# Layer-1 linear attention: value projection after the context product, next transposes after the mixture product, normalising three chunks ahead, bias inside the mixture

## Time and profile before

| | us |
|---|---|
| median of 3 runs | 2877.11 |
| lowest and highest run | 2875.28, 2880.65 |
| the profiled execution's own time | 2888.25 |
| its span in the trace | 2886.4 |
| TensorE busy / VectorE busy / ScalarE busy in that span | 2232.8 / 1739.1 / 1091.7 |

### The profile page before, as it was taken

The page is one execution under the profiler, slowest core; times in us unless marked ns, Lnnn a source line. Parts: engine busy times, 40 slices in busy tenths (PEclk is TensorE's granted clock), DMA queues, the critical chain, the costliest instruction groups (busy, mean ns, idle before and its releaser), DMA issues. The chain is left out here.

```text
span 2886.4 us, 46647 instructions
## 1 busy us (share of the span) xinstructions
PE 2232.8 (77%) x13745; PEld 1698.1 (59%) x13746; DVE 1739.1 (60%) x4327; ACT 1091.7 (38%) x2700; POOL 832.6 (29%) x757
## 2 busy tenths in 40 slices
PE   4978958867377731575999951775999899989999
PEld 3874548857365720464666630664888555547887
DVE  5557965563477358841355568824556678755555
ACT  1653316541044100353544412452333266653332
POOL 2544525437403740475000010773000122200000
PEclk9998969965597556797999985997999899989999
DMA  4120001156605676356122254553000324310000
GB/s 155 38 62 4 1 32 42 42 212 135 169 1 189 144 201 104 69 120 151 45 60 50 54 152 68 107 121 87 1 0 0 87 62 100 90 22 5 7 7 12
DMA packets 283976, 217.01 MB, mean 75 GB/s; under 512 B 103140, under 2 KB 254481, under 8 KB 280753
## 3 DMA queue, kind: packets, MB, share of 16 engines
q1 hardware_dynamic: 249648, 181.06, 23.1%
q0 software_dynamic: 34176, 34.09, 7.2%
HBM read 148.95 MB, written 65.17 MB: 74 GB/s over the span
## 5 line engine op out<-in xcount | busy, mean ns | idle before, releaser
L162 POOL TENSOR_TENSOR fields<-ln_t,power 128x4 f32<-128x4 f32 x96 | 98.0, 1050 | 381.7 <-DVE ln_t L155 381.6
L3368 DVE TENSOR_REDUCE s_mx<-s_sa 128x2 f32<-128x512 f32 x256 | 166.2, 685 | 50.8 <-PE s_sa L3518 49.5
L3448 ACT ACTIVATE s_e<-s_sc 128x512 f32<-128x512 f32 x256 | 149.4, 600 | 98.2 <-PE s_sc L3537 96.1
L3114 PE MATMUL s_z<-s_t,s_mix_h 128*128 128x256 f32 x768 | 171.3, 379 | 0.0
L2019 POOL DMA_INDIRECT acc_dram<-s_yo,s_to_i x96 | 152.6, 1590 | 47.3 <-issue 27.4
L2007 POOL DMA_INDIRECT s_xg<-rows_dram,s_from_i x96 | 94.5, 985 | 223.4 <-DVE s_to_i L2140 195.3
L3114 PEld LDWEIGHTS s_z<-s_t,s_mix_h 128*128 128x128 f32 x768 | 145.9, 190 | 20.6 <-issue 1.0
L2324 PE MATMUL s_hu<-s_xgt,s_w 128*128 128x128 f32 x768 | 119.3, 302 | 9.0 <-issue 8.1
L191 PE MATMUL s_tp<-ident,xn 128*128 128x128 f32 x192 | 39.8, 344 | 108.6 <-DVE xn L181 106.9
L573 DVE SCALAR_TENSOR_TENSOR s_hs<-s_ha,s_b,s_sg 128x128 f32<-128x128 f32 x312 | 87.8, 344 | 51.7 <-issue 28.2
L3164 PE MATMUL s_z<-xnt,s_wt_w 128*128 128x512 f32 x256 | 117.4, 613 | 1.5 <-ACT xnt L197 1.5
(11 more groups left out here) (549 smaller groups left out, 6014.9 us busy)
## 6 DMA issues: line engine op xcount, KB each, us to landing
s_w<-in_L_ffn_W_dram SPq DMA_DIRECT2D x96, 256.0 KB
s_share<-share_dram SPq DMA_DIRECT2D x32, 512.0 KB, 6.0
acc_dram<-s_zero SPq DMA_DIRECT2D x24, 512.0 KB, 6.1
acc_dram<-fields SPq DMA_DIRECT2D x4, 2048.0 KB, 11.6
fields<-acc_dram SPq DMA_DIRECT2D x16, 512.0 KB, 6.0
table_dram<-s_table_rows SPq DMA_DIRECT2D x2, 3136.0 KB, 9.2
s_wg<-in_L_ffn_w_gate_dram SPq DMA_DIRECT2D x64, 96.0 KB
s_wu<-in_L_ffn_w_up_dram SPq DMA_DIRECT2D x64, 96.0 KB
```

What stands on the lines that cost most here:

```text
L162: pool.tensor_tensor(core.rstd[:, tiles], core.ln_t[:, 2, tiles], core.power[:, 0:CT], ALU.pow).then_inc(s.scale_ready.sem, 1)
L3114: last = pe.matmul(bank(n)[:, o, :], weights[:, f, o * P:(o + 1) * P], src[:, f, :], start=f == 0, stop=f == HALF - 1)
L3368: dve.tensor_reduce(mx[:, i, t, 2 * pairs:2 * pairs + 2], sa[:, n % 2, :, :], AX.X, ALU.max).then_inc(max_done.sem, 1)
L3448: act.activation(e[:, n % RING, :, :], sc[:, n % 2, :, :], ACT.Exp).then_inc(exp_done.sem, 1)
```

```diff
--- before.py
+++ after.py
@@ -1663,12 +1663,14 @@
 
         @block.vector
         def _(dve):
-            def maxima(c, u):
+            def maxima(c):
                 dve.wait_ge(projected.sem, projected.past(3 * c))
                 dve.tensor_reduce(kmax[:, :], kp[:, :, :].rearrange("p (b t) n -> p b (t n)", b=BATCHES), AX.X, ALU.max,
                                   negate=True).then_inc(max_ready.sem, 1)
                 dve.wait_ge(projected.sem, projected.past(3 * c + 1))
                 dve.tensor_reduce(qmax[:, :], qp[:, :, :], AX.X, ALU.max, negate=True).then_inc(max_ready.sem, 1)
+
+            def keep_v(c, u):
                 dve.wait_ge(projected.sem, projected.past(3 * c + 2))
                 dve.tensor_copy(vs[:, u, :, :], vp[:, :, :]).then_inc(v_kept.sem, 1)
 
@@ -1682,26 +1684,27 @@
             ln_scales_dve(dve, core, s)
             ln_dve(dve, core, s, 0, 0)
             ln_dve(dve, core, s, 1, 1)
-            maxima(0, 0)
+            maxima(0)
+            keep_v(0, 0)
+            ln_dve(dve, core, s, 2, 0)
             invert(0, 0)
             dve.wait_ge(w_loaded.sem, 80)
 
-            def body(c, u, ahead=2):
+            def body(c, u, ahead=3):
                 if ahead > 0:
-                    maxima(c + 1, 1 - u)
+                    maxima(c + 1)
                 dve.wait_ge(ctx_done.sem, ctx_done.past(c))
                 dve.tensor_copy(ctxt[:, :, :], cm[:, 0, :, :]).then_inc(ctx_kept.sem, 1)
+                if ahead > 0:
+                    keep_v(c + 1, 1 - u)
                 dve.wait_ge(mix_done.sem, mix_done.past(c))
                 for b in range(BATCHES):
-                    last = dve.tensor_scalar(mix[:, b, :], cm[:, 1, b, :], ksum[:, u, b:b + 1], None, ALU.mult)
+                    last = dve.scalar_tensor_tensor(mix[:, b, :], cm[:, 1, b, :], ksum[:, u, b:b + 1], bias[:, :], ALU.mult, ALU.add)
                 last.then_inc(mix_kept.sem, 1)
+                if ahead > 2:
+                    ln_dve(dve, core, s, c + 3, 1 - u)
                 if ahead > 0:
                     invert(c + 1, 1 - u)
-                if ahead > 1:
-                    ln_dve(dve, core, s, c + 2, u)
-                xs = rows(core.x, c * CT, CT)
-                dve.tensor_tensor(xs, xs, bias[:, :].unsqueeze(1).to_broadcast([P, CT, P]), ALU.add)
-                dve.drain()
                 dve.wait_ge(y_done.sem, y_done.past(c))
                 for j in range(CT):
                     xj = core.x[:, bass.ds(c * CT + j, 1), :]
@@ -1710,9 +1713,9 @@
                 dve.drain()
                 new_sums_dve(dve, core, c)
 
-            each_pair(dve, 0, CHUNKS - 2, body)
-            body(CHUNKS - 2, 0, 1)
-            body(CHUNKS - 1, 1, 0)
+            each_pair(dve, 0, CHUNKS - 4, body)
+            for c in range(CHUNKS - 4, CHUNKS):
+                body(c, c % 2, CHUNKS - 1 - c)
 
         @block.scalar
         def _(act):
@@ -1760,6 +1763,8 @@
                     last = pe.matmul(qp[:, j, :], core.xnt[:, u, j * P:(j + 1) * P], wm["Wq"][:, :],
                                      start=True, stop=True)
                 last.then_inc(projected.sem, 1)
+
+            def project_v(c, u):
                 pe.wait_ge(v_kept.sem, v_kept.past(c - 1))
                 pe.wait_ge(x_added.sem, x_added.past(c - 2))
                 for j in range(CT):
@@ -1770,6 +1775,7 @@
             ln_pe(pe, core, s, 0, 0)
             pe.wait_ge(w_loaded.sem, 80)
             project(0, 0)
+            project_v(0, 0)
             ln_pe(pe, core, s, 1, 1)
 
             def body(c, u, ahead=2):
@@ -1791,10 +1797,14 @@
                         j = b * (N // P) + t
                         last = pe.matmul(cm[:, 0, b, :], vs[:, u, j, :], kn[:, j, :], start=t == 0, stop=t == N // P - 1)
                 last.then_inc(ctx_done.sem, 1)
+                if ahead > 0:
+                    project_v(c + 1, 1 - u)
                 pe.wait_ge(ctx_kept.sem, ctx_kept.past(c))
                 for b in range(BATCHES):
                     last = pe.matmul(cm[:, 1, b, :], ctxt[:, b, :], wm["Wo"][:, :], start=True, stop=True)
                 last.then_inc(mix_done.sem, 1)
+                if ahead > 1:
+                    ln_pe(pe, core, s, c + 2, u)
                 pe.wait_ge(mix_kept.sem, mix_kept.past(c))
                 pe.wait_ge(turn_kept.sem, turn_kept.past(2 * c + 1))
                 if ahead > 0:
@@ -1802,8 +1812,6 @@
                 for j in range(CT):
                     last = pe.matmul(vp[:, j, :], qt[:, j, :], mix[:, j // (N // P), :], start=True, stop=True)
                 last.then_inc(y_done.sem, 1)
-                if ahead > 1:
-                    ln_pe(pe, core, s, c + 2, u)
 
             each_pair(pe, 0, CHUNKS - 2, body)
             body(CHUNKS - 2, 0, 1)
```

## The result

| us | before | after |
|---|---|---|
| median of 20 runs each | 2880.67 | 2872.11 |
| lowest and highest | 2875.28, 2890.55 | 2864.89, 2881.01 |
| span of the profiled execution | 2886.4 | 2877.4 |
| the changed stage in that span | 81.32 | 68.05 |
| start of the last product, one chunk to the next | 8.98 (mean of six) | 6.87 (each of six) |

The ratio is 0.9968, with a 95% interval of 0.9959 to 0.9977: 8.6 us between the medians, 6.6 to 11.8 us by the interval. A stage is measured here from the first VectorE operation of its normalisation to that of the next stage.

What follows compares the result with a forecast made beforehand. The alternation of TensorE and VectorE was taken to bound the changed stage, with neither engine full. Filling three TensorE waits would cut a chunk from 9.02 to 7.4 us, 1.6 x 7 = 11 us, giving 2866 us, range 2861 to 2873.

Steps and rivals of the forecast that it cites:

- The waits are filled: Layer-1 attention: TensorE's waits for context copy (0.52 us), scaled mixture (0.78) and normalised rows (0.62), 1.92 a chunk, all go.
- A chunk of 7.4 us: Changed stage: a chunk falls from 9.02 us to 7.4, both engines needing near 7.1 and still waiting now and then.
- Six chunks, one more for the two at the end: Changed stage: 1.6 us saved in six full chunks and about one more for the two at the end, 11 us.
- the extra normalising: Ahead of the stage's loop: lies beside TensorE's first projections and costs at most its own 1.2 us.
- VectorE near its limit with the bias gone: Changed stage: bias addition (0.68 us) goes, leaving VectorE 6.4 us of work a chunk, about 7 with drains and hand-overs.
- Nothing in later stages changes, so the gain reaches the end: Later stages change only their start, so the 11 us should reach the end: 2866 us.
- a forecast gain of 11 us: Whole kernel: 1.6 us a chunk times 7, won in the changed stage.
- the 2866 forecast: Whole kernel: predicted time of 2866 us, range 2861 to 2873, after the 11 us gain.
- The way to the other side: Later stretch: the stage's shift changes its granted clock; 72 us at 0.7 not 0.9 gives back 20 us, 2886; slower 0.06.

## Why the prediction was right in direction and range, and where its sum was off

**The main cause.** The kernel became 8.6 us faster because its layer-1 attention became 13.3 us shorter, 81.32 to 68.05: TensorE there has work of the next chunk to do where it stood while VectorE copied the context, scaled the mixture and normalised the next rows. A chunk fell from 8.98 to 6.87 us. For the stage this is shown by undoing parts: with the bias put back where it was, the new order alone gave a stage of 70.29 us, 11.0 of the 13.3 us. With only the value projection put back ahead of the context product it took 72.44, with only the transposes put back behind the last product 71.73. That 8.6 of the 13.3 us reach the end is measured; what took the rest is open, as said below.

**The waits are filled: right, except for one.** The forecast was that all three waits of TensorE, 0.52, 0.78 and 0.62 us a chunk, would be filled. The waits for the context copy and for the normalised rows are gone; the latter went with the earlier normalising, as the transposes showed no wait when they alone were put back in their old place. Of the one for the scaled mixture 0.42 us is left. From the mixture product by way of VectorE's scaling to the last product it takes 1.46 us, hardly less than the 1.49 before, and the transposes fill 0.44 of it. That VectorE now also copies the values in between matters little: with that copy back ahead of the context copy it was 1.42.

**A chunk of 7.4 us: too long, 6.87 measured.** This is the step that was mis-sized. TensorE's need was taken as 9.02 - 1.92 = 7.1 us, with the idle times that the timeline shows ahead of its entries, and 0.3 us were added for waits that remain. But an entry's shown end lies behind the start of what follows: eight matmuls show 1.06 us, and the next work starts 0.89 after their start. So the idle time shown is shorter than what the wait costs. The three lines are from before, after and after:

```profile
820.44 1.06 PE L1792 MATMUL s_cm<-s_kn,s_vs 128*128 128x128 f32 x8
...
819.60 1.06 PE L1771 MATMUL s_vp<-s_w_Wv,xnt 128*128 128x128 f32 x8
...
816.09 0.60 PE L1784 MATMUL s_ktp<-ident,s_ke 128*128 128x128 f32 x4
```

From start to start, in us:

| from | before | the same work with no wait behind it (after) | the wait cost | shown as |
|---|---|---|---|---|
| context product to mixture product | 1.57 (820.44 to 822.01) | 0.89 (818.71 to 819.60) | 0.68 | 0.52 |
| mixture product to last product | 1.49 (822.01 to 823.50) | 0.44 (820.50 to 820.94) | 1.05 | 0.78 |
| last product to transposes | 1.78 (823.50 to 825.28) | 1.00 (815.09 to 816.09) | 0.78 | 0.62 |

The three waits cost 2.51 us and not 1.92. After the change 0.58 us is left (1.02 us from the transposes to the last product, 820.94 to 821.96, where four transposes with work behind them take 0.44), and not 0.3. That is 1.9 us won, and the last 0.2 lie in entries that follow each other more closely, such as the query projection 0.86 us behind the key projection instead of 0.96. So TensorE's own need is near 6.3 us (6.87 - 0.58) and not 7.1, and the gain was 2.1 us a chunk and not 1.6.

**Six chunks, one more for the two at the end, and the extra normalising.** The six chunks gave 12.6 us. The ends gave 0.6 and not the 1.6 of another chunk: from the last product of the seventh chunk to the next stage it is 9.70 us before and after, and from the start of the stage to the last product of the first chunk 17.13 instead of 17.76. The extra normalising ahead of the loop took VectorE 1.11 us, and it cost nothing that this stretch shows.

**VectorE near its limit with the bias gone: about right in the new order.** It was said that VectorE would have 6.4 us of work a chunk, about 7 with drains and hand-overs, and stand level with TensorE. After the change it is busy for 35.76 of 41.22 us (six chunks, 5.96 each, five of them with a chunk to normalise) and has 0.39 to 0.47 us of waiting for the value projection left in a chunk. The bias addition, 0.68 us a chunk, is worth 2.24 us in the stage in the new order; in the whole time no run shows that part. With the bias moved alone, in the old order, the stage stayed at 81.32 us: VectorE then waited 0.54 us for the key projection instead. The gain of that part in the stage exists only because the order changed.

By occupancy the old stage pointed elsewhere. Six chunks, before and after:

```profile
805.49:859.35 53.86, 42.48 (x300) 35.46 (x301) 42.52 (x133) 23.94 (x90) 0.00 (x0) 1.00 0.00 0
...
808.22:849.44 41.22, 38.28 (x296) 34.03 (x296) 35.76 (x124) 23.81 (x90) 0.00 (x0) 1.00 0.00 0
```

Before, VectorE was busy for 42.52 of 53.86 us, 79%, and TensorE's weight load for 35.46, 66%. The Trainium skill, Perfetto Trace Analysis, section "Identifying the Most-Contended Engine", calls the engine of the highest occupancy the most contended and says to optimise it first, and to judge TensorE by its share of peak arithmetic and by weight-load time, since the busy share of the matmul row is not a good measure. Taking 9% of VectorE's work away alone (42.52 to 38.79 us busy) gave 0.00 us here, so in this stage the measurement decides against the first half of that, as far as taking work away goes; what VectorE and TensorE wait for told more. The matmul row stood at 79% before and 93% after, the weight loads at 66% and 83% (34.03 of 41.22 us): both rose as the gaps closed, and no run shows which is the better measure.

**"Nothing in later stages changes, so the gain reaches the end": missed.** 13.3 us were won in the stage and 8.6 at the end. In eight traces, three with the old order and five with the new, the stages behind the changed one, without the layer-3 attention, took 3.0 us more with the new order (on the means; ranges 1707.4 to 1709.1 and 1710.4 to 1712.7). Of these 1.8 lie in the second feed-forward of layer 2, whose ranges don't overlap either. The stages ahead of the changed one took 2.1 us more, with overlapping ranges. 13.3 - 3.0 - 2.1 = 8.2 comes near the 8.6 measured, but the sum leaves out the layer-3 attention, whose mean is 4.8 us shorter with the new order in these traces, so it doesn't settle where the rest went. What causes the 3 us wasn't settled either. Stages ahead of the changed one run before it starts, so if they do differ, the shift of the stage can't be the only cause; that the program's instructions are laid out otherwise is a rival that no run tests.

So there was luck in the number. Two errors of opposite sign, a gain too small in the stage and none lost outside it, left a forecast gain of 11 us beside the 8.6 measured. And it was counted from 2877.11 us, the median of three runs, where twenty gave 2880.67. So 2872.11 lies 6.1 us above the 2866 forecast and 0.9 below the end of the range; 3.6 of the 6.1 come from the base.

**The way to the other side: seen, but with its cause not shown.** It was said that the shift of the stage could change the clock of a later stretch and give back 20 us. The layer-3 attention, which the change doesn't touch, took from 297.2 us at a granted clock of 0.94 to 310.0 at 0.90, and two traces of one and the same kernel before differ by 10.5 us in it. But it is long and short with both orders, at most 12.8 us apart where 20 were feared, and nothing ties it to the shift. How much this hides is seen from the kernel with the bias moved alone: its stage is exactly as long as before, and its median was 14.0 us higher (2890.99 against 2876.99), more than this change moves, with all six runs above all ten of before. The traced execution of it, the fastest of the six (span 2885.3 us), is 9.7 us longer than the second trace of before (2875.6), and 10.3 us more lie in the layer-3 attention. Why this kernel is slow in all its runs stays open. So the whole time alone would not show what a change of this size in one stage is worth; the length of the stage does.

## What to carry to other kernels

Where two engines hand work to and fro, look for independent work of the next round to put on the engine that waits, ahead of the operation that waits; the cost of a wait on TensorE is read from start to start against the same entries without a wait, not from the idle time shown ahead of them. Operations taken from one engine bring nothing while the loop of hand-overs lets it wait anyway, as the bias addition showed (0.00 us in the old order, 2.24 in the new), and begin to count when the order has closed the gaps. A gain of a few tenths of a per cent is better read from the length of the changed stage in the trace than from the total, and then the unchanged stages are added up as well, over several traces, to see what reaches the end.

## What the runs showed of the hardware that was not expected

The time of an untouched stage moved by 12.8 us (297.2 to 310.0) with the TensorE clock that it was granted. In the first trace of the kernel before, in the layer-3 attention:

```profile
2510.00:2520.00 10.00, 9.19 (x96) 5.33 (x92) 8.80 (x21) 6.69 (x14) 2.64 (x3) 1.00 0.21 58
2520.00:2530.00 10.00, 8.05 (x84) 5.03 (x81) 7.29 (x18) 5.40 (x11) 0.00 (x0) 1.00 0.74 164
2530.00:2540.00 10.00, 10.00 (x63) 5.04 (x65) 5.62 (x11) 4.97 (x11) 0.00 (x0) 0.53 0.37 76
2540.00:2550.00 10.00, 10.00 (x57) 5.69 (x58) 4.79 (x11) 3.96 (x7) 0.00 (x0) 0.50 0.00 0
```

The clock fell from 1.00 to 0.50, that is from 2.4 to 1.2 GHz, behind a stretch in which TensorE was still busy for 8.05 of 10 us, and for the 20 us after it TensorE did 120 matmuls where the 20 us ahead had 180. What made it fall there and not in the second trace isn't shown. DMA moved 164 GB/s in the stretch ahead of the fall, but that alone isn't it: in the second trace of the same kernel it moved 196 GB/s, and the clock stayed at 1.00 there and in the 20 us behind.

```profile
2520.00:2530.00 10.00, 9.46 (x98) 5.82 (x96) 8.50 (x19) 6.66 (x13) 0.00 (x0) 1.00 0.77 196
2530.00:2540.00 10.00, 9.34 (x95) 5.59 (x93) 7.72 (x16) 6.78 (x14) 0.00 (x0) 1.00 0.17 39
```
